# Running sums of a scan group begun two units earlier, and inputs stepped two units ahead

## What was changed

Group g + 2's `sums_along` is issued in the seventh unit of group g (it was the first unit of group g + 1), with `cut_first` there and `beyond` one unit later; the sums of group 1 come before the first differences. `cut_pieces` and `spread_pieces` come one unit earlier, and ScalarE's order within a unit changes. `xdt` gets four buffers instead of two and is made two units ahead instead of one.

```diff
+        NX, X_AHEAD = 4, 2
-        xdt, toff = (S.sb2(n, [128, DI]) for n in ("xdt", "toff"))
+        xdt, toff = S.sb2("xdt", [128, DI], NX), S.sb2("toff", [128, DI])
...
+        ALONG_AT = GROUP - 2
...
 # GpSimd; to_end and within read xdt[n % NX] in the same way
-                done(pool, yd_ready, n - PAIRS)
+                done(pool, yd_ready, n - NX)
...
-            step_in(0)
+            for n in range(X_AHEAD):
+                step_in(n)
             to_end(0)
...
                 keep(n)
+                if n + X_AHEAD < UNITS:
+                    step_in(n + X_AHEAD)
                 if n + 1 < UNITS:
-                    step_in(n + 1)
                     to_end(n + 1)
...
# TensorE
             sums(0)
+            sums_along(1)
             for n in range(E_AHEAD):
                 differences(n)
...
-                if n // GROUP + 1 < NG:
-                    if n % GROUP == 0:
-                        sums_along(n // GROUP + 1)
-                    if n % GROUP == 2:
-                        sums(n // GROUP + 1)
+                if n % GROUP == ALONG_AT and n // GROUP + 2 < NG:
+                    sums_along(n // GROUP + 2)
+                if n % GROUP == 2 and n // GROUP + 1 < NG:
+                    sums(n // GROUP + 1)
...
# ScalarE
             copy_rates(1)
+            cut_first(1)
...
                     exponentials(n + E_AHEAD)
+                if g + 1 < NG:
+                    if n % GROUP == 0:
+                        cut_second(g + 1)
+                    if n % GROUP == 2:
+                        spread_pieces(g + 1)
+                        decays(g + 1)
+                if n % GROUP == ALONG_AT and g + 2 < NG:
+                    cut_first(g + 2)
                 if n + 2 < UNITS:
                     take_turned(n + 2)
-                if g + 1 < NG:
-                    if n % GROUP == 0:
-                        cut_first(g + 1)
-                    if n % GROUP == 1:
-                        cut_second(g + 1)
-                    if n % GROUP == 2:
-                        decays(g + 1)
-                    if n % GROUP == 3:
-                        spread_pieces(g + 1)
-                if g + 2 < NG and n % GROUP == 5:
+                if g + 2 < NG and n % GROUP == 4:
                     copy_rates(g + 2)
...
# VectorE
+            beyond(1)
             weigh(0)
...
-                if n // GROUP + 1 < NG:
-                    if n % GROUP == 0:
-                        beyond(n // GROUP + 1)
-                    if n % GROUP == 2:
-                        cut_pieces(n // GROUP + 1)
+                if n % GROUP == ALONG_AT + 1 and n // GROUP + 2 < NG:
+                    beyond(n // GROUP + 2)
+                if n % GROUP == 1 and n // GROUP + 1 < NG:
+                    cut_pieces(n // GROUP + 1)
```

More of the change, by code:

```diff
@@ L1502, in step_in @@
                 wait_loaded(pool, n)
-                done(pool, yd_ready, n - PAIRS)
+                done(pool, yd_ready, n - NX)
                 at = DI + P * HEADS
                 steps = buffer(u, n)[:, at:at + HEADS].unsqueeze(2).to_broadcast([128, HEADS, HP])
-                pool.tensor_tensor(heads(xdt[P][:]), heads(buffer(u, n)[:, 0:DI]), steps, ALU.mult).then_inc(xdt_ready[P], 1)
+                pool.tensor_tensor(heads(xdt[n % NX][:]), heads(buffer(u, n)[:, 0:DI]), steps, ALU.mult).then_inc(xdt_ready[P], 1)
             def to_end(n):
@@ L1514, in to_end @@
                 to_the_end = decay(n, LATER).unsqueeze(1).unsqueeze(3).to_broadcast([128, 2, HEADS, HP2])
-                pool.tensor_tensor(xdd[P][:].rearrange("p t (h c) -> p t h c", h=HEADS), halves(xdt[P]), to_the_end, ALU.mult).then_inc(xdd_ready[P], 1)
+                pool.tensor_tensor(xdd[P][:].rearrange("p t (h c) -> p t h c", h=HEADS), halves(xdt[n % NX]), to_the_end, ALU.mult).then_inc(xdd_ready[P], 1)
             def keep(n):
@@ L1642, in within @@
                         rows = slice(half * HALF, (half + 1) * HALF)
-                        ins = pe.matmul(yd_ps[half * HALF:half * HALF + SIDE, cols], m_[P][rows, h], xdt[P][rows, cols], start=True, stop=True)
+                        ins = pe.matmul(yd_ps[half * HALF:half * HALF + SIDE, cols], m_[P][rows, h], xdt[n % NX][rows, cols], start=True, stop=True)
                 ins.then_inc(yd_ready[P], 1)
```

## The computation

```python
Acum = cumsum(dt * A)                                  # per chunk and head
Lmat = where(tri, exp(Acum[q] - Acum[s]), 0)
xdt  = x * dt
Y_diag = einsum(C[q], B[s], Lmat[q, s], xdt[s])        # within the chunk
states = einsum(B, exp(Acum[-1] - Acum), xdt)
S      = exp(Acum[-1]) * S + states                    # from chunk to chunk
Y_off  = einsum(C, S_before, exp(Acum))
y      = Y_diag + Y_off + x * D
```

## Baseline

| | |
|---|---|
| time, median of 3 runs | 1075.36 us (1072.95 to 1078.49) |
| profiled execution: its time, its span | 1069.15 us, 1067.3 us |
| busy, share of the span: PE, DVE, ACT, POOL | 84%, 60%, 48%, 47% |
| busy in 640 to 960 us, of 40 us each: PE | 38.5 to 39.6 |
| the same: DVE, ACT, POOL | 33.7 to 36.1, 19.9 to 21.0, 35.6 to 37.0 |
| granted TensorE clock in 640 to 960 us | 1.00 |
| TensorE idle before L1602, the first differences | 9.1 us, of it 9.0 for the DMA of the spread |

### Its profile

How to read it: one execution, slowest core, us unless ns; L and a number is a source line. 1 busy time by engine, 2 the same in 40 slices (tenths; PEclk the granted TensorE clock), 3 DMA queues, 4 the chain that set the end, 5 groups by cost and what they waited for, 6 DMA issues and landing times. The chain is left out here.

```text
span 1067.3 us, 31531 instructions; the slowest of 8 cores (1057.0 to 1067.3 us)
## 1 busy us (share of the span) xinstructions
PE 897.4 (84%) x12794; PEld 761.9 (71%) x12794; DVE 640.7 (60%) x1073; ACT 515.7 (48%) x1072; POOL 504.1 (47%) x543
## 2 busy tenths in 40 slices
PE   2199999497997896899985189999999999999297
PEld 1177777497997794588775178888888888887176
DVE  1622222001213672688898468888888888898495
ACT  2134444253343331577986345555555555554375
POOL 2310000000000503566451379999999989899350
PEclk9999999698897896999998589999999999999599
DMA  9356687768841200134365745456665766662782
GB/s 181 80 176 180 196 188 191 226 161 212 220 135 24 87 1 9 69 95 148 121 186 145 189 108 139 130 159 181 190 183 154 188 185 182 175 186 81 203 217 60
DMA packets 150678, 158.59 MB, mean 149 GB/s; under 512 B 72037, under 2 KB 144437, under 8 KB 148598
## 3 DMA queue, kind: packets, MB, share of 16 engines
q1 hardware_dynamic: 144998, 140.96, 49.2%
q10 hardware_dynamic: 5536, 15.61, 5.4%
HBM read 96.91 MB, written 65.25 MB: 152 GB/s over the span
## 5 line engine op out<-in xcount | busy, mean ns | idle before, releaser
L1726 ACT ACTIVATE sc_e<-sc_ps_diff 128x336 f32<-128x336 f32 x224 | 89.2, 448 | 163.3 <-PE sc_ps_diff L1605 163.0
L1643 PE MATMUL sc_ps_yd<-sc_xdt,sc_m 64*56 64x32 f32 x5376 | 161.7, 214 | 3.9 <-issue 2.3
L1643 PEld LDWEIGHTS sc_ps_yd<-sc_xdt,sc_m 64*56 64x56 f32 x5376 | 148.6, 128 | 18.6 <-issue 5.1
L105 POOL TENSOR_TENSOR mo_gl<-space,mo_gh 96x1344 fp32r<-96x1344 f32 x1 | 4.4, 4417 | 231.6 <-ACT mo_gh L698 231.6
L1515 POOL TENSOR_TENSOR sc_xdd<-sc_xdt,sc_ecum 128x384 f32<-128x384 f32 x112 | 100.3, 896 | 22.9 <-ACT sc_ecum L1718 8.2
L655 DVE TENSOR_TENSOR space<-tp_ps_tp,space 96x448 f32<-96x448 f32 x42 | 23.5, 613 | 138.6 <-PE tp_ps_tp L610 137.8
L1506 POOL TENSOR_TENSOR sc_xdt<-sc_u 128x384 f32<-128x384 f32 x112 | 94.4, 843 | 23.6 <-PE sc_ps_yd L1643 21.7
L645 ACT COPY tp_o<-tp_ps_op 56x896 f32<-56x896 f32 x36 | 59.4, 1650 | 89.8 <-PE tp_ps_op L600 89.8
L1795 DVE TENSOR_TENSOR sc_m<-sc_e,sc_ps_misc 128x672 f32<-128x672 f32 x112 | 94.3, 842 | 9.9 <-PE sc_ps_misc L1612 9.9
L1524 POOL TENSOR_TENSOR sc_kept<-sc_state,sc_ecum 128x384 f32<-128x384 f32 x112 | 93.8, 838 | 0.0
L916 POOL TENSOR_TENSOR si_u<-si_u,si_part 128x448 f32<-128x448 f32 x56 | 66.4, 1186 | 47.3 <-ACT si_part L1001 41.9
(11 more groups left out here) (224 smaller groups left out, 2336.8 us busy)
## 6 DMA issues: line engine op xcount, KB each, us to landing
sc_u<-u SPq DMA_DIRECT2D x112, 178.5 KB
y<-sc_y SPq DMA_DIRECT2D x56, 168.0 KB
first<-sc_y SPq DMA_DIRECT2D x52, 168.0 KB
sc_first<-first SPq DMA_DIRECT2D x52, 168.0 KB
so_y<-y SPq DMA_DIRECT2D x22, 336.0 KB, 9.3
toeplitz<-tables SPq DMA_DIRECT2D x56, 126.0 KB
gated_w<-pr_xo SPq DMA_DIRECT2D x56, 126.0 KB
gated_h<-pr_xo SPq DMA_DIRECT2D x56, 126.0 KB
```

The lines of the kernel that those rows point to most:

```text
L1643: ins = pe.matmul(yd_ps[half * HALF:half * HALF + SIDE, cols], m_[P][rows, h], xdt[P][rows, cols], start=True, stop=True)
L1726: act.activation(e[n % NE][:, hs].rearrange("p h q -> p (h q)"), diff_ps[:, half, 0:HALF_E], ACT.Exp).then_inc(e_ready, 1)
```

## Expected

The prediction took TensorE, working in program order, to set the pace in the scans. It summed 8 us (VectorE's remainder) + 2 (start) - 2 (ScalarE's order) = 8 us gained, 1067 us, eight times in ten between 1058 and 1077.

## On the chip

Change in run time: -0.45%.

| | before | after |
|---|---|---|
| median, 21 runs each | 1073.39 us | 1069.03 us |
| lowest, highest | 1066.05, 1082.22 us | 1060.89, 1091.32 us |
| profiled execution: its time, its span | 1069.15, 1067.3 us | 1069.03, 1067.2 us |

The ratio is 0.9955, 95% interval 0.9937 to 0.9972: 0.45% faster, 3.0 to 6.8 us of 1073.39 us. Two runs of the kernel after, 1081.28 and 1091.32 us, fell into a slower state in which four of the cores show a lower granted clock (0.86 to 0.89 against 0.92 to 0.94), and all ratios leave such runs out.

A forecast was written before the change was run, and what follows sets the result against it.

The forecast's parts named there:

- The loss per unit: Second unit of a group: 0.72 us lost waiting for VectorE's new state; 0.6 us expected back in 13 groups, 8 us.
- the 0.72: Unit from 703.60 to 707.31 us: takes 3.71 us without extra products, against an ordinary 2.99 us, so 0.72 us lost.
- The start: Start of the scans: group 1's sums slide into TensorE's wait for the first spread, giving back 1.47 us and more, 2 us.
- ScalarE's new order: Third unit of a group: two spread transfers, and decays ahead of copies TensorE needs; charged 0.15 us a group, 2 us.
- GpSimd was not quite off the path: GpSimd's freer stepping: removes waits of GpSimd that were claimed to be off the path; nothing counted.
- first term: Scans: 0.6 us of each 0.72 us lost to VectorE's late state comes back, for 13 groups, 8 us gained.
- a gain that was not counted: GpSimd's freer stepping, claimed to remove only waits off the path; nothing counted.
- a charge that did not come: Third unit of a group: ScalarE's new order, charged 0.15 us a group, 2 us.

## Review

### Why the prediction was right in its cause and wrong in its sizes

The kernel became 0.45% faster, 1073.39 to 1069.03 us (ratio 0.9955, 0.9937 to 0.9972), where 1067 us was forecast from 1075.36 us, some 8 us. So the gain is about half of the forecast one, a change within 0.5%, to which the prediction gave 0.30 against 0.58 for a larger gain. That 1069 lies so near to 1067 is in part luck: the kernel before came out 2 us faster, at 1073.39, and the stated range, 1058 to 1077, holds that time too. The main cause is the one forecast: VectorE took the remainder of a group's sums while ScalarE's first piece was still to come, was late with the new state, and TensorE, which sets the pace, stood for it in the second unit of a group (a unit is one chunk of one pair of directions, and eight units are a group). With the remainder alone taken one unit later in the kernel before, everything else unchanged, that wait goes from 2.9 us a core to nothing, the second unit of the first seven groups from 3.68 to 2.98 us, and the kernel takes 0.994 of its time (0.9904 to 0.9976), as much as the whole change gives, within the intervals.

Step by step:

- **The loss per unit was there, the count of groups was not.** "I count 0.6 us of the 0.72 back, for 13 groups: 8 us" is the step that failed. The second unit takes 3.68 us only in the groups of the first half, seven of them; in the second half it takes 2.98 us before and after. The loss needs the wait behind the first piece and a result of two additions right after it. In the second half the two additions belong to the other pair, the wait (0.79 us in one unit) is followed by one addition, and the state is in time. So VectorE's 14 waits, 15.4 us in all, cost TensorE time in seven groups alone; one stood ahead of the first unit, and six were off the path. Nor was the wait the whole of the 0.72 us: the second of the two additions started inside a product of GpSimd and took 1.10 us, against 0.69 with the remainder out of the way, which by these two numbers is an estimated 0.4 us of the 0.72. This part came back only in some of the units. After the change the unit takes 3.20 us in groups 2 to 7, for in 25 of 48 such units the addition again meets a product and takes some 1.20 us, and 3.00 us in the first: 6 x 0.48 + 0.7 = 3.6 us, not 8.
- **The start was worth 0.9 us, not 2.** The first sums slide into TensorE's wait for the spread, the DMA that lays out the pieces of the sums, as forecast, but from the first differences, the products that wait for the spread, to the second unit it is 6.74 us after against 7.63 before (mean of eight cores). The spread itself landed no earlier: 16.2 us from the first sums to the first differences after, 15.7 before (14.2 to 16.9 on single cores). On the slowest core TensorE began the first differences at 616.24 us before and at 618.44 after, behind its wait. Its granted clock was 0.50 of its full speed, 1.2 of 2.4 GHz, at 616 to 622 us before and 1.00 from 623; after, it was 0.50 at 618 to 624 and 1.00 only from 625. The sums were run mostly at the low clock in both. After, they are run in the wait, but more of the first unit's own products fall into the low clock than before, which is the likely reason, and no run tried it alone. The two stretches, before and then after (PE, PEld, DVE, ACT and POOL busy us, then granted clock, DMA share, GB/s):

```profile
622.00:623.00 1.00, 1.00 (x29) 0.93 (x24) 0.36 (x1) 0.26 (x1) 0.00 (x0) 0.71 0.10 22
623.00:624.00 1.00, 1.00 (x33) 0.88 (x33) 0.00 (x0) 0.68 (x3) 0.00 (x0) 1.00 0.00 0
```

```profile
622.00:624.00 2.00, 2.00 (x22) 1.20 (x14) 1.47 (x4) 0.45 (x1) 1.15 (x2) 0.50 0.89 208
624.00:625.00 1.00, 1.00 (x19) 0.78 (x21) 0.55 (x1) 1.00 (x3) 1.00 (x2) 0.58 0.07 20
```

- **ScalarE's new order cost nothing**, where 2 us were charged: the third unit takes 3.86 us against 3.85.
- **GpSimd was not quite off the path.** No gain was counted for it. With GpSimd's two units ahead alone, the eighth unit of a group of the first half falls from 3.24 to 2.98 us, 7 x 0.26 = 1.8 us. Before, VectorE's second addition started beside a product of GpSimd and took 1.22 us instead of 0.69; another beat of GpSimd parts the two. With the new sums alone, and GpSimd as before, the eighth unit falls to 2.98 us just the same, so it is the beat and not the freedom that counts. The rows give the size: in the kernel before, 358 of these additions start inside a product with 0.14 us or more of it to go, and nearly all end 0.41 to 0.42 us after the product does; one that meets no product takes 0.56 us. The Trainium skill, "SBUF — State Buffer", section "SBUF: two separate sides", says that VectorE and GpSimd share a port pair as an exclusive lock, which a VectorE operation with two SBUF inputs needs as well. The trace agrees: an addition of two SBUF tensors that starts 0.02 us into a product of 0.83 us takes 1.22 us, as if it had to wait the product out.
- **A cost was left out: TensorE's instructions.** TensorE stops in the middle of products of one kind, with nothing to wait for, and 45 of 46 such gaps end 1.2 to 1.7 us after a 16 KB load on the instruction queue. That it stops for these loads is read from this timing; no run changed them. These stops grow from 2.6 to 4.7 us a core (5.9 in a second profile); in the seventh unit, where the sums now stand, gaps over 0.3 us sum to 2.2 us against 0.6. Not all of it is the sums' place, for with GpSimd's two units ahead alone the stops are 4.1 us a core too. With the sums in the fifth unit it is 0.7 us there and 3.6 us in all, but the time, 0.9967 (0.9938 to 0.9995), does not part from the 0.997 (0.9946 to 0.9994) of the kernel after on the same chip.

Added up: 3.6 + 1.8 + 0.9 us gained, 2.1 us more stops and 0.08 us in each of six groups of the first half for the sums' new place (3.77 us against 3.73, and the other of the two units 2.98 against 2.94) lost, 3.7 us. In the two profiles, a core takes 3.0 us less in the mean from the first differences to the start of the last unit (365.2 against 368.2). Both lie in the lower part of the measured 3.0 to 6.8 us. The forecast came near because an oversized first term and an uncharged cost partly met a gain that was not counted and a charge that did not come.

What stays open: whether the new sums at all have a use beside the remainder's place. The change without GpSimd's part took 0.9978 (0.9954 to 1.0002), GpSimd's part alone 0.9983 (0.9954 to 1.0011), the one moved line 0.994 (0.9904 to 0.9976); the intervals overlap. Also open is why the instructions come late in the seventh unit. The data moved at the time does not explain it: in the first half of that unit the rate is 1.26 times the mean of its group after and 1.20 before (groups 2 to 7), and it is 1.6 times in the fifth unit, where the stops are 0.2 us.

### What to carry to other kernels

A wait that recurs in every group is not a loss in every group: look at one group of each kind (here each half of the loop) and multiply only by the groups in which the pacing engine stood. Before a pipeline is deepened, try the one consumer whose place in an engine's order makes the others late; moving it by one step gave here, within the intervals, what the whole rebuild gave. When two engines seem to take their turns freely, look at the length of an operation and not only at the waits: here an addition of 0.56 us grew to 1.22 us beside a product of another engine, and no wait was named. When the engine that sets the pace loses its waits, read its stops without a named wait next, since they may take part of the gain back.

### What the runs showed that was not expected

Instructions are loaded while the kernel runs: the page counts 102 loads of 16 KB on one instruction queue, 1.67 MB, and TensorE's stops end behind them, up to 2.66 us in one gap and 2.6 to 5.9 us a core over the scans. VectorE's additions of two SBUF tensors nearly all end 0.41 to 0.42 us after the GpSimd product that they start in, so a shift of beat by a few tenths of a microsecond lengthens or shortens a unit. And work that was moved into a wait did not hand back its own length: the sums of the second group took 1.47 us before and were put into a wait of 9.0 us, and 0.89 us came back, while TensorE's granted clock still stood at 0.50 for more of the first unit's other products.
